# Second layer of a two-layer graph network: where three small operands lie, and a column of ones per head in the values

### What does this kernel compute?

```python
# layer 1, per channel
m = relu(x[src]) + 1e-7
ex = exp(m - segment_max(m, dst)[dst])
x1 = layernorm(x + (x + segment_sum(ex / segment_sum(ex, dst)[dst] * m, dst)) @ W + b)
# layer 2, 8 heads of 12 channels
Q, K, V = x1 @ Wq + bq, x1 @ Wk + bk, x1 @ Wv + bv        # each (nodes, 8, 12)
E = edge_attr @ We + be                                   # (edges, 8, 12)
score = exp(clip((K[src] * Q[dst] / sqrt(12) * E).sum(-1), -5, 5))   # one number per edge and head
h = segment_sum(V[src] * score, dst) / (segment_sum(score, dst) + 1e-6)
out = layernorm(x1 + h)
```

### What was edited?

In layer 2 the row of numbers 0 to 63 is copied once into both PSUM banks in which the sums are made, beside those sums, and the one-hot compare reads it there. ScalarE writes the exponential of the scores into the same banks, and VectorE reads it there when it weighs the values. The key-value row grows from 192 to 200 floats: each head's 12 values are followed by a 13th column, which the projection makes a constant one (weight 0, bias 1), so that one multiplication over 104 columns gives weighted values and weights together. The value weights are therefore loaded in pieces of 12 floats. The order of columns in the sums changes with it. The core of the diff (the branch that isn't run left out):

```diff
-W1 = D + HEADS
+HV = HD + 1
+W1 = HEADS * HV
+KV = D + W1
...
-        key_value = nc.dram_tensor("key_value", (NT * P, 2 * D), FP32, kind="Internal").ap()
+        key_value = nc.dram_tensor("key_value", (NT * P, KV), FP32, kind="Internal").ap()
...
-        rows = sb("rows", [P, R1, G, 2 * D])
+        rows = sb("rows", [P, R1, G, KV])
...
         ps_sum1 = [banks[0:W1, 5 + b, 0:WIN] for b in range(2)]
+        ps_iota = [banks[:, 5 + b, WIN:2 * WIN] for b in range(2)]
+        ps_exp = [banks[:, 5 + b, 2 * WIN:2 * WIN + G * HEADS].rearrange("p (a b) -> p a b", b=HEADS)
+                  for b in range(2)]
...
-            sp.dma_start(wqkv_sb[:, :], wqkv).then_inc(s_w, 16)
+            sp.dma_start(wqkv_sb[:, 0:2 * D], wqkv[:, 0:2 * D]).then_inc(s_w, 16)
+            sp.dma_start(wqkv_sb[:, 2 * D:D + KV].rearrange("p (h e) -> p h e", e=HV)[:, :, 0:HD],
+                         wqkv[:, 2 * D:3 * D].rearrange("p (h e) -> p h e", e=HD)).then_inc(s_w, 16)
...
-                    nc.scalar.activation(vals[:, b, 0:n, D:W1], score[:, b, 0:n, :], ACT.Exp).then_inc(s_exp1, 1)
+                    nc.scalar.activation(ps_exp[b][:, 0:n, :], score[:, b, 0:n, :], ACT.Exp).then_inc(s_exp1, 1)
...
+            weight = wqkv_sb[:, 2 * D:D + KV].rearrange("p (h e) -> p h e", e=HV)[:, :, HD:HV]
+            link(V.memset(weight, 0.0))
+            V.memset(weight[D:D + 1, :, :], 1.0)
...
-                V.tensor_tensor(onehot1[:, g % RO, 0:n, :], iota_w[:, 0:WIN].unsqueeze(1).to_broadcast([P, n, WIN]),
+                V.tensor_tensor(onehot1[:, g % RO, 0:n, :], ps_iota[g % 2].unsqueeze(1).to_broadcast([P, n, WIN]),
                                 rel[:, g, 0:n].unsqueeze(2).to_broadcast([P, n, WIN]), ALU.is_equal).then_inc(s_oh1, 1)
...
-                    V.tensor_tensor(vals[:, b, 0:n, 0:D].rearrange("p a (h d) -> p a h d", d=HD),
-                                    rows[:, r, 0:n, D:2 * D].rearrange("p a (h d) -> p a h d", d=HD),
-                                    vals[:, b, 0:n, D:W1].unsqueeze(3).to_broadcast([P, n, HEADS, HD]),
+                    V.tensor_tensor(vals[:, b, 0:n, :].rearrange("p a (h e) -> p a h e", e=HV),
+                                    rows[:, r, 0:n, D:KV].rearrange("p a (h e) -> p a h e", e=HV),
+                                    ps_exp[b][:, 0:n, :].unsqueeze(3).to_broadcast([P, n, HEADS, HV]),
                                     ALU.mult).then_inc(s_vals, 1)
...
+                dve.wait_ge(s_ev, NT)
+                for b in range(2):
+                    V.tensor_copy(ps_iota[b], iota_w[:, 0:WIN]).then_inc(s_iota, 1)
+                dve.wait_ge(s_iota, 2)
                 make_onehot1(0)
                 make_onehot1(1)
```

More of the change, by code:

```diff
@@ L103, in build @@
         x1t = sb("x1t", [D + 1, CN])
-        qkv = sb("qkv", [P, 2, CT, 3 * D])
+        qkv = sb("qkv", [P, 2, CT, D + KV])
         ys = sb("ys", [P, CT, D])
@@ L117, in build @@
         w0_sb = sb("w0_sb", [D + 1, D])
-        wqkv_sb = sb("wqkv_sb", [D + 1, 3 * D])
+        wqkv_sb = sb("wqkv_sb", [D + 1, D + KV])
         we_sb = sb("we_sb", [D + 1, D])
@@ L132, in build @@
         e_state, e_row, e_diff, e_query, e_proj, e_prod = (
-            line[:, lo * D:hi * D] for lo, hi in ((3, 6), (6, 8), (8, 10), (10, 11), (11, 12), (12, 13)))
+            line[:, lo:hi] for lo, hi in ((3 * D, 6 * D), (6 * D, 6 * D + KV), (9 * D, 11 * D), (11 * D, 12 * D),
+                                          (12 * D, 13 * D), (13 * D, 14 * D)))
         onehot1 = onehot[:, :, :, :].rearrange("p a b c -> p (a b c)")[:, 0:RO * G * WIN].rearrange(
@@ L143, in build @@
         ps_xt = banks[0:D, 3, :]
-        ps_qkv = [banks[:, 4 + b, 0:3 * D] for b in range(2)]
+        ps_qkv = [banks[:, 4 + b, 0:D + KV] for b in range(2)]
         ps_misc = banks[:, 7, :]
@@ L198, in build @@
         s_qw = [sem(f"s_qw{r}") for r in range(RE)]
+        s_iota = sem("s_iota")
         s_oh1 = sem("s_oh1")
@@ L279, in store_tables @@
                 sp.dma_start(key_value[lo:hi, :].rearrange("(k p) c -> p k c", p=P),
-                             qkv[:, b, 0:n, D:3 * D]).then_inc(s_kvw[b], 16)
+                             qkv[:, b, 0:n, D:D + KV]).then_inc(s_kvw[b], 16)
             def store_out(c):
@@ L449, in _ @@
             pe.wait_ge(s_wi, 1)
-            pe.wait_ge(s_w, 48)
+            pe.wait_ge(s_w, 64)
             def turn_merged(c):
@@ L785, in _ @@
             V.tensor_reduce(both[:, 0:1], xmax[:, :], AX.X, ALU.max).then_inc(s_both, 1)
-            dve.wait_ge(s_w, 48)
+            dve.wait_ge(s_w, 64)
             V.tensor_scalar(wqkv_sb[:, 0:D], wqkv_sb[:, 0:D], float(HD) ** -0.5, None, ALU.mult).then_inc(s_wi, 1)
@@ L841, in quotients @@
                 V.memset(sums1[:, o:o + n * P], 0.0).then_inc(s_zero1, 1)
-                V.tensor_scalar(zr[:, 0:n, :], ps_z[:, 0:n, D:W1], EPS_Z, None, ALU.add).then_inc(s_zr, 1)
+                z = ps_z[:, 0:n, :].rearrange("p k (h e) -> p k h e", e=HV)
+                V.tensor_scalar(zr[:, 0:n, :], z[:, :, :, HD], EPS_Z, None, ALU.add).then_inc(s_zr, 1)
                 dve.wait_ge(s_zr, 2 * c + 1)
@@ L846, in quotients @@
                 V.tensor_tensor(ys[:, 0:n, :].rearrange("p k (h d) -> p k h d", d=HD),
-                                ps_z[:, 0:n, 0:D].rearrange("p k (h d) -> p k h d", d=HD),
+                                z[:, :, :, 0:HD],
                                 zr[:, 0:n, :].unsqueeze(3).to_broadcast([P, n, HEADS, HD]), ALU.mult).then_inc(s_quot, 1)
@@ L1037, in _ @@
                 e_score = e_prod[:, 0:HEADS]
-                total = e_state[:, D:W1]
                 with dve.Fori(0, NG * G * P) as n:
@@ L1041, in _ @@
                     V.tensor_tensor(e_query, e_query, e_row[:, 0:D], ALU.mult).then_inc(s_one1, 1)
-                    dve.wait_ge(s_one1, n * 5 + 1)
+                    dve.wait_ge(s_one1, n * 4 + 1)
                     V.tensor_tensor(e_query, e_query, e_proj, ALU.mult).then_inc(s_one1, 1)
-                    dve.wait_ge(s_one1, n * 5 + 2)
+                    dve.wait_ge(s_one1, n * 4 + 2)
                     V.tensor_reduce(e_score, e_query.rearrange("p (h d) -> p h d", d=HD), AX.X, ALU.add).then_inc(s_one1, 1)
-                    dve.wait_ge(s_one1, n * 5 + 3)
+                    dve.wait_ge(s_one1, n * 4 + 3)
                     V.tensor_scalar(e_score, e_score, -CLIP, CLIP, ALU.max, ALU.min).then_inc(s_clip1, 1)
                     dve.wait_ge(s_eexp1, n + 1)
[L1049 to L1054, removed]
+                    V.tensor_tensor(e_row[:, D:KV].rearrange("p (h e) -> p h e", e=HV),
+                                    e_row[:, D:KV].rearrange("p (h e) -> p h e", e=HV),
+                                    e_score.unsqueeze(2).to_broadcast([1, HEADS, HV]), ALU.mult).then_inc(s_one1, 1)
+                    dve.wait_ge(s_one1, n * 4 + 4)
+                    V.tensor_tensor(e_state[:, 0:W1], e_state[:, 0:W1], e_row[:, D:KV], ALU.add).then_inc(s_new1, 1)
                 for c in range(NC):
```

### What does the profiler show before the change?

How to read it: one execution, slowest core, us unless ns; L and a number is a source line. 1 busy time by engine, 2 the same in 40 slices (tenths; PEclk the granted TensorE clock), 3 DMA queues, 4 the chain that set the end, 5 groups by cost and what they waited for, 6 DMA issues and landing times.

```text
span 4247.2 us, 46750 instructions
## 1 busy us (share of the span) xinstructions
PE 2827.3 (67%) x13152; PEld 2513.4 (59%) x13152; DVE 2114.4 (50%) x5595; ACT 817.5 (19%) x1958; POOL 3180.3 (75%) x3330
## 2 busy tenths in 40 slices
PE   3555555555555555555577778887777788887776
PEld 3444444444544444444476667777777677777776
DVE  5444444444444444444445555555555555555555
ACT  1222222222222222222211111111111111111111
POOL 7777777777777777777577777777777777777776
PEclk7766666666566676666677776666677766666776
DMA  4222222222222222222144444444444444444443
GB/s 109 45 45 45 51 45 45 45 51 45 45 45 51 45 45 45 51 45 45 42 129 130 128 131 129 128 128 127 133 127 129 129 131 130 128 128 131 129 129 101
DMA packets 289435, 376.50 MB, mean 89 GB/s; under 512 B 153301, under 2 KB 195958, under 8 KB 289174
## 3 DMA queue, kind: packets, MB, share of 16 engines
q0 software_dynamic: 132864, 245.03, 23.4%
q1 hardware_dynamic: 156310, 128.41, 10.9%
HBM read 353.82 MB, written 19.32 MB: 88 GB/s over the span
## 4 chain that ended last, share of the span: by engine, by line
POOL 74%; issue 24%; PE 1%; DVE 0%; DMA 0%; ACT 0%; POOLq 0%; SPq 0%; DVEq 0%; ACTq 0%
POOL rows L417 74%; PE banks L502 1%; PE banks L480 0%; DMA rows<-key_value,src_i 0%; DMA rows<-in_x,src_i 0%; DMA key_value<-qkv 0%; DMA src_i<-in_src 0%; PE banks L565 0%; DVE outs L872 0%; DVE merged L804 0%; PE banks L471 0%; POOLq L65 0%; PE banks L463 0%; DVE bn L856 0%; ACT x1t L624 0%
## 5 line engine op out<-in xcount | busy, mean ns | idle before, releaser
L417 POOL DMA_INDIRECT rows<-key_value,src_i x1661 | 1599.7, 963 | 539.1 <-issue 506.0
L417 POOL DMA_INDIRECT rows<-in_x,src_i x1661 | 1579.2, 951 | 506.7 <-issue 506.1
L502 PE MATMUL banks<-ex,onehot 128*128 128x192 f32 x3322 | 1023.3, 477 | 888.6 <-issue 884.8
L502 PEld LDWEIGHTS banks<-ex,onehot 128*128 128x128 f32 x3322 | 859.7, 286 | 1037.4 <-issue 1032.9
L880 DVE SCALAR_TENSOR_TENSOR ex<-banks,ex 128x384 f32<-128x384 f32 x416 | 231.7, 557 | 1122.8 <-ACT ex L652 1121.8
L930 DVE TENSOR_TENSOR prod<-rows,banks 128x384 f32<-128x384 f32 x416 | 230.3, 554 | 965.1 <-DMA rows<-key_value,src_i 964.9
L534 PE MATMUL banks<-we_sb,ea 97*128 97x96 f32 x3322 | 634.9, 353 | 0.0
L534 PEld LDWEIGHTS banks<-we_sb,ea 97*128 97x128 f32 x3322 | 584.5, 263 | 0.0
L554 PE MATMUL banks<-ident,onehot 128*128 128x128 f32 x832 | 245.3, 391 | 442.3 <-DVE onehot L778 439.8
L565 PEld LDWEIGHTS banks<-onehot,vals 128*104 128x104 f32 x3322 | 529.0, 247 | 4.0 <-DVE vals L936 4.0
L565 PE MATMUL banks<-onehot,vals 128*104 128x64 f32 x3322 | 525.9, 325 | 3.6 <-DVE vals L936 3.6
(11 more groups left out here) (98 smaller groups left out, 1410.8 us busy)
## 6 DMA issues: line engine op xcount, KB each, us to landing
ea<-in_edge_t SPq DMA_DIRECT2D x415, 192.0 KB
rows<-in_x,src_i POOLq DMA_INDIRECT x1661, 2.5
rows<-key_value,src_i POOLq DMA_INDIRECT x1661
qw<-query SPq DMA_DIRECT2D x832, 24.0 KB
key_value<-qkv SPq DMA_DIRECT2D x24, 384.0 KB, 3.1
x<-in_x SPq DMA_DIRECT2D x7, 672.0 KB, 7.5
query<-qkv SPq DMA_DIRECT2D x24, 192.0 KB, 2.4
out<-outs SPq DMA_DIRECT2D x24, 192.0 KB
```

Source lines behind the costliest of these rows:

```text
L417: pool.indirect_dma_start(out=to[0:n, r, u, :], out_offset=None, in_=table, in_offset=bass.IndirectOffsetOnAxis(ap=src_i[0:n, g * G + u:g ...
L502: last = nc.tensor.matmul(ps_sum0[b], onehot[:, r, u, :], ex[:, b, u, :], start=u == 0, stop=u == n - 1)
```

### How fast was the old version?

| | before |
|---|---|
| time, median of 3 runs (range) | 4247.65 us (4246.69 to 4251.85) |
| profiled execution: time / span | 4248.71 us / 4247.2 us |
| busy share of the span: GpSimd (POOL) | 75% |
| TensorE matmul / weight load | 67% / 59% |
| VectorE (DVE) | 50% |
| ScalarE (ACT) | 19% |
| chain of waits, by engine | POOL 74%, issue 24%, PE 1% |
| granted TensorE clock, mean | 0.69 of full speed |
| second layer, 2400 to 3200 us: DMA share, GB/s | 0.48, 129 |

### Did it help?

Faster: a run takes 0.62% less time than it did.

| | before | after |
|---|---|---|
| time, median of 8 runs (range) | 4250.77 us (4246.69 to 4255.71) | 4224.54 us (4222.02 to 4226.80) |
| profiled execution: time / span | 4248.71 / 4247.2 us | 4215.38 / 4213.9 us |
| GpSimd in layer 2: 1661 gathers, busy | 1599.7 us | 1571.4 us |
| DMA share and GB/s, 2200 to 3000 us | 0.48, 129 | 0.51, 134 |

The ratio of the times is 0.9938, with a 95% interval of 0.9927 to 0.9949: 26.2 us, or 0.6%, faster. The first line is measured anew: the three runs of 4247.65 us that stood there before the change was timed, and five more.

The account below looks back on a forecast made before the run. GpSimd's gathers were taken to bound both layers. From 4247.65 us, 15 ns times 1661 gathers saves 25 us, less two or three staying with node work and perhaps 1 us of weight load: 4225 us, range 4217 to 4243.

Parts of the forecast that it names:

- That GpSimd sets the time and work on VectorE is free: Both layers: 1661 gathers each on GpSimd set the time; VectorE, idle half of it, gains or costs nothing by itself.
- That long gathers come from VectorE's two SBUF inputs: Layer 2: gathers begun during the compare or weighing, both inputs in SBUF, run long; a PSUM input should end that.
- the three rows that the prediction had: Gathers took 1.24 us just after the compare began, 1.05 us amid the weighing, 0.95 us in the PSUM-input product.
- The size, 15 ns a gather or 25 us, less 2 or 3 that stay: Layer 2: gathers fall from 963 to about 948 ns, times 1661 is 25 us; two or three us may stay.
- the node work: Keeps its SBUF inputs, so two or three us of the gain may stay with it.
- The cost of wider rows: Layer 2 gathers: rows of 800 instead of 768 bytes should cost nothing.
- piecewise weight load: Kernel start: loading the value weights in pieces may cost 1 us.
- the prediction's way to slower: Layer 2: rows of 800 bytes lengthen each gather by another 10 ns, about 4265 us; chance 0.05 for slower by over 0.2%.
- The 12 ns by which a gather of layer 2 was longer than one of layer 1: Between layers, with the row doubled: 12 ns per gather, put down to VectorE, not row size.

### Why was the prediction right?

The main cause: a gather on GpSimd, which sets the time in both layers, was held up when it began while VectorE ran an instruction with two SBUF inputs (199 of the 200 with over 0.15 us of it to go), and the change gave the two such instructions that every group of layer 2 has a PSUM input. In the two traces, gathers over 0.965 us fell from 229 to 7 of 1661, and what they took beyond the usual 0.947 us from 25.1 to 1.1 us. Those 24.0 us are the measured gain of 26.2 us but for 2, which is within its interval (21.7 to 31.0 us). With the two operands put back into SBUF and all else kept, 284 gathers were long again, all of them begun in the two instructions, and the kernel took 4249.7 us where the kernel before took 4237.9 on the same chip.

**That GpSimd sets the time and work on VectorE is free.** Right. GpSimd's gathers and the time between them are the chain of waits after as before (74% and 24%). With three more compares per group added to the changed kernel, 1.08 us of VectorE work that reads PSUM, the gain stayed (29.7 us under the kernel before, ratio 0.9932; the change itself 0.9938).

**That long gathers come from VectorE's two SBUF inputs.** Right, and it can be told more exactly than from the three rows that the prediction had. In the kernel before, the lengthening is what was left of the VectorE instruction when the gather began, less 0.13 us (median over the 228 long ones that began in the compare or the weighing; 201 of them lie between 0.12 and 0.14). The gather at 3072.00 us met a weighing that ended at 3072.23, and took 0.10 us more; the one at 3073.36 met a compare that ended at 3073.75, and took 0.29 us more. Of the 267 that began with under 0.13 us of such an instruction to go only 23 were long, those in the clip. That is how 346 gathers began in the compare and only 161 were long. Of the gathers that began with over 0.15 us of one of the two instructions to go, 199 of 200 were long before and 0 of 261 after. One thing the prediction's words leave out: the 23 were only 0.02 to 0.03 us longer, together 0.6 us, and began 0.02 to 0.04 us after the clip of the scores had begun, with 0.14 to 0.16 us of it to go. The clip has one input, in SBUF, so instructions with two SBUF inputs weren't the only ones beside which gathers were longer. What in the hardware holds a gather up no run shows.

**The size, 15 ns a gather or 25 us, less 2 or 3 that stay.** Right: held-up time of 25.1 us was there and 24.0 of it went. The page shows 963 - 946 = 17 ns, or 28.3 us; but 3 ns of the 17 are in the undisturbed gather too (median 949 before, 946 after). They aren't the change's: the gathers of layer 1, which it doesn't touch, fell by the same 3 ns (median 947 before, 944 after), and the kernel before with nothing but wider rows had 946 and 944. These 5 us, and 3 us of the same kind in layer 1 (951 to 949 ns on the page), are most of why the profiled spans differ by 33.3 us and the times by 26.2. Two or three us were to stay with the node work, a guess that no row of before gives; 1.1 us stayed, nearly all in the residual addition, which still has two SBUF inputs.

That the forecast of 4225 us met 4224.5 within half a microsecond is partly luck. The terms gave a gain of about 22.7 us and 26.2 were measured, and the kernel before, from whose 4247.65 us the forecast was counted, came out at 4250.77 when it was timed again; the two differences cancel.

**The cost of wider rows and of the piecewise weight load.** The weight load was put at 1 us, a guess that no row of before gives, and cost nothing that shows: VectorE waited 5.32 us for the weights, 0.28 before (the two rows below, of before and after), but GpSimd's first gathers followed one another without a gap over 0.35 us in both traces. Wider rows were put at nothing: they don't lengthen an undisturbed gather (2 ns above layer 1 of the same trace with 768 bytes and with 800), which rules out the 10 ns each of the prediction's way to slower. With only the rows widened the kernel was 4.4 us slower than before (ratio 1.0011, 1.0002 to 1.0020); 2.6 us of that show as more time in held-up gathers, which can't arise where none is held up. What the rest is stays open. In the changed kernel it is too small to be seen: it gained 26.2 us with 24.0 us of held-up time gone.

```profile
35.07 0.21 DVE L787 TENSOR_SCALAR wqkv_sb<-wqkv_sb 97x96 f32<-97x96 f32 x1 [0.28 <-DMA we_sb<-in_we]
40.37 0.21 DVE L799 TENSOR_SCALAR wqkv_sb<-wqkv_sb 97x96 f32<-97x96 f32 x1 [5.32 <-DMA we_sb<-in_we]
```

**The 12 ns by which a gather of layer 2 was longer than one of layer 1** were put down to VectorE and not to the row's size. Right for 10 of them: spread over all gathers, the long ones cost 15 ns each in layer 2 and 5 ns in layer 1, half of the 5 in two gathers of over 3 us at the start. Layer 1 shows the same cause: its own one-hot compare has two SBUF inputs too, and of the 27 gathers that began with over 0.15 us of it to go, 26 were long. After the change layer 2, with rows of 800 bytes, is at 946 ns and layer 1, with 384 bytes, at 949, of which its own long gathers are 5 ns. The other 2 ns stand between the medians of the layers in every trace (949 and 947 before, 946 and 944 after), so the change didn't touch them; whether they are the row's size or the busier DMA engines (DMA share 0.21 at 400 to 1200 us, 0.48 at 2200 to 3000 us, before) was not tested.

**What wasn't foreseen: the parts are worth more than the whole seems to be.** With both operands back in SBUF and the column of ones kept, the kernel was 11.8 us slower than before. From there, moving the numbers gave 20.3 us and moving the exponential 19.1. Wider rows alone, in the kernel before, cost 4.4 of the 11.8. So the column of ones with its wider rows and longer weighing is a loss as long as the operands lie in SBUF. Its use, argued from the code and not run apart, is that the weighing can take the exponential from PSUM and still leaves the weights in `vals`.

### What carries over to other kernels?

Where GpSimd's indirect DMAs set the time, look at how long each takes, not at the mean: a narrow floor (here 0.945 to 0.948 us) with some above it was the sign of another engine here. Set the long ones against VectorE's timeline, and give the instructions in which they begin an operand in PSUM, even a constant copied there once; here the VectorE instructions took the same time (the compare 415 ns from SBUF and 414 from PSUM, the weighing over 104 columns 584 and 580). Instructions that VectorE has time for can still cost: three extra compares a group, in idle time, cost 23.5 us more from SBUF than from PSUM, and from PSUM nothing that shows.

### What did the runs show of the hardware?

- In the run with both operands back in SBUF, the 284 long gathers, all begun in the compare or the weighing, were longer by what that instruction had left less 0.128 us (median; the middle eight in ten 0.125 to 0.132 us). Beside the three extra compares from SBUF the length mostly went by the end of the one that ran, not of all three: gathers that began with some 0.4, 0.7 or 1.0 us of the three left were 0.24, 0.23 and 0.20 us longer on average, those with 0.5 or 0.8 us left 0.01 to 0.03 us. The longest gather of layer 2, 1.81 us, was nevertheless in that run: it began 0.18 us into the first of the three, and its 0.87 us more fit the end of the clip behind them, 1.00 us after its start, less 0.13.
- Over the second layers of all traces 72 gathers began 0 to 0.04 us after the start of one of the compares (the extra ones too) or weighings with two SBUF inputs. 32 were long; 40 weren't, and there the VectorE instruction was longer: the weighing 0.64 us instead of 0.58 in the kernel with the exponential alone in SBUF (7 cases), the extra compare 0.47 instead of 0.42 (24 cases).
- In the kernel after, none of the gathers of layer 2 that began in the compare (284), the weighing (234) or the product of L957 (244), each with one SBUF and one PSUM input, or in the sum over heads with its single SBUF input (123) was over 0.965 us. The 7 that were long began elsewhere: 6 in the residual addition with two SBUF inputs, one 0.08 us longer in the scaling of the output, with 0.21 us of it to go. Beside the clip of the scores, with one SBUF input and an SBUF output, gathers were long by 0.02 to 0.03 us: 23 in the kernel before, 4 in the one with the exponential alone in SBUF.
- The time of an undisturbed gather of 128 rows hardly followed the row's size: 0.95 us and 0.30 us of issue at 384, 768 and 800 bytes. By medians layer 2 is 2 ns longer than layer 1 in the same trace, with 768 bytes as with 800.
- The kernel before took 4237.9, 4246.2 and 4238.9 us on three chips and 4250.8 us in the comparison, and the undisturbed gather's median in layer 2 was 946 to 949 ns over the traces, with layer 1's moving along. Over 3322 gathers 3 ns are 10 us, so gains of this size have to be read within one chip.
